# Twelve pieces of the down weights split behind the attention, with other orders on three engines after its last tile

**Trace summary.** How to read it: one execution, slowest core, us unless ns; L and a number is a source line. 1 busy time by engine, 2 the same in 40 slices (tenths; PEclk the granted TensorE clock), 3 DMA queues, 4 the chain that set the end, 5 groups by cost and what they waited for, 6 DMA issues and landing times. The chain is left out here.

```text
span 676.9 us, 17581 instructions
## 1 busy us (share of the span) xinstructions
PE 616.9 (91%) x5231; PEld 463.1 (68%) x5232; DVE 468.6 (69%) x1434; ACT 371.9 (55%) x777; POOL 332.5 (49%) x331
## 2 busy tenths in 40 slices
PE   5999999999988988888849999999999999999991
PEld 2666566666665656655527999999999999856660
DVE  4766768789899999999545666666666666556650
ACT  1698898678878778777524333333333333333330
POOL 2544575776767877676540333333333333432322
PEclk9999999999999999999869999999999999999997
DMA  7745632221221321210142333333333344443321
GB/s 221 302 145 222 206 101 65 79 80 40 79 79 49 104 78 48 65 41 33 62 134 59 64 65 65 62 62 62 62 62 62 62 63 72 63 64 57 56 32 23
DMA packets 42834, 56.79 MB, mean 84 GB/s; under 512 B 5488, under 2 KB 38128, under 8 KB 41744
## 3 DMA queue, kind: packets, MB, share of 16 engines
q0 software_dynamic: 13344, 17.97, 15.6%
q1 hardware_dynamic: 24880, 23.51, 12.1%
q10 hardware_dynamic: 4544, 14.48, 6.0%
HBM read 32.59 MB, written 23.35 MB: 83 GB/s over the span
## 5 line engine op out<-in xcount | busy, mean ns | idle before, releaser
L1463 POOL DMA_INDIRECT out<-attn,token_of x71 | 110.4, 1554 | 210.6 <-DVE attn L1281 157.5
L1792 PE MATMUL bank<-v_pad,up_sb 128*128 128x256 f16 x1344 | 155.6, 273 | 0.2 <-DVE v_pad L1286 0.2
L1792 PEld LDWEIGHTS bank<-v_pad,up_sb 128*128 x1344 | 131.3, 98 | 15.7 <-issue 0.7
L675 ACT ACTIVATE attn<-bank 128x512 f32<-128x512 f32 x128 | 66.1, 603 | 38.4 <-PE bank L1572 38.4
L1416 POOL DMA_INDIRECT routed_rows<-rows,slot_of x64 | 71.2, 1113 | 17.2 <-issue 15.3
L736 ACT ACTIVATE q_work<-bank,unscale 128x512 f32<-128x512 f32 x56 | 38.4, 687 | 73.0 <-PE bank L1792 72.9
L1293 DVE SCALAR_TENSOR_TENSOR attn<-bank,hid_scale,q_work 128x512 f32<-128x512 f32 x56 | 42.0, 751 | 49.1 <-PE bank L1792 49.1
L1758 PE MATMUL bank<-down_sb,phi 128*128 x448 | 75.1, 273 | 0.1
L1498 PE MATMUL bank<-wqk_sb,xT 128*128 128x512 f32 x128 | 63.1, 616 | 2.0 <-DVE rot_parts L875 1.4
L1758 PE MATMUL bank<-down_small,xT 128*128 x224 | 61.1, 273 | 0.0
L742 ACT ACTIVATE phi<-attn 128x512 f16<-128x512 f32 x56 | 35.0, 626 | 40.8 <-DVE attn L1293 40.8
(11 more groups left out here) (189 smaller groups left out, 1309.2 us busy)
## 6 DMA issues: line engine op xcount, KB each, us to landing
up_sb<-w_up ACTq DMA_DIRECT2D x8, 1024.0 KB, 5.2
rot_parts<-routed_rows SPq DMA_DIRECT2D x28, 260.0 KB, 3.3
xin<-x SPq DMA_DIRECT2D x32, 128.0 KB, 2.3
xT<-x_t SPq DMA_DIRECT2D x32, 128.0 KB, 3.2
down_sb<-w_down ACTq DMA_DIRECT2D x8, 512.0 KB, 6.8
out<-acc SPq DMA_DIRECT2D x32, 128.0 KB, 2.4
rot_parts<-routed_rows SPq DMA_DIRECT2D x15, 130.0 KB, 2.1
out<-attn,token_of POOLq DMA_INDIRECT x71, 3.9
```

What stands on the lines that cost most here:

```text
L675: nc.scalar.activation(attn[:, g, :, :], ps_scores[g][:, :], ACT.Relu).then_inc(attn_cut, 1)
L1463: pool.indirect_dma_start(out=out[:, :], out_offset=bass.IndirectOffsetOnAxis(ap=token_of[:, w, :], axis=0), in_=y[:, u, :], in_offset=Non ...
L1792: last = nc.tensor.matmul(dst[:, q * 2 * P:(q + 1) * 2 * P], w[:, part * PIECE + n0:part * PIECE + n0 + P], rows_T[:, b, c, :], start=c == ...
```

**Old kernel.**

| profiled execution | |
|---|---|
| its own time, and its span | 678.75 us, 676.9 us |
| PE busy in the span | 616.9 us (91%) |
| DVE busy | 468.6 us (69%) |
| ACT busy | 371.9 us (55%) |
| POOL busy | 332.5 us (49%) |
| PE busy from 340 to 352 us, behind the attention | 3.62 of 12 us, granted clock 0.64 |
| PE busy from 376 to 400 us, in the routed stage | 24.00 of 24 us, granted clock 1.00 |

**Task.**

```python
x = x + attn(layernorm(x), Wq, Wk, Wv, Wo)   # 16 heads of 16; rotary, phi = elu + 1
    # causal: Y_t = q_t (sum_{s<=t} k_s v_s^T) / max(q_t . sum_{s<=t} k_s, 1e-6)
x = x + ffn(layernorm(x), norm_scale, w_router, w_up, w_down)
    # rms_norm, scores = xn @ w_router.T, top 2 of 8 experts, softmax of the two
    # up: 256 -> 2 x 512, h = u * silu(gate); down: 512 -> 256; sum of both by weight
```

**Modification.** Before, the 48 pieces were shared out over the attention's steps 12 to 29, three, three and two per step. Now each of these steps takes two, and twelve (down pieces 4 to 15) are left: ACT and DVE split them behind the last attention tile and in the first steps of the routed stage. Besides, at the last tiles: ACT norms the rows, then takes the exponential of the routing weights, and only then writes the residual rows; DVE writes the weights of the last tile but one behind the statistics of the last tile; POOL writes the token numbers a step earlier, waiting for the earlier scatter from the same buffer and no longer for the normed rows. PE's products that bridge the wait are 20 and no longer 21.

```diff
-WARM, WARM_MORE = 21, 6
+WARM, WARM_MORE = 20, 6
...
         for k in range(tiles - 2 - FIRST_SPLIT):
-            splits_at.append(splits_at[-1] + (3, 3, 2)[k % 3])
-        assert splits_at[-1] == up_pieces + down_pieces
+            splits_at.append(splits_at[-1] + 2)
+        late_pieces = list(range(splits_at[-1], up_pieces + down_pieces))
+        assert len(late_pieces) == 12 and late_pieces[0] > up_pieces
...
# ScalarE
+                if n == tiles + 1:
+                    for p in late_pieces[0:2]:
+                        high_piece(p)
                 if alive(n - 2) and last_steps:
-                    second_norm(n - 2)
+                    normed_rows(n - 2)
                 if group_ended(n - 2) is not None and last_steps:
                     gap_exp(group_ended(n - 2))
+                if alive(n - 2) and last_steps:
+                    residual_rows(n - 2)
...
             nc.scalar.activation(unread[:, :], minus_half, ACT.Silu)
+            for p in late_pieces[2:8]:
+                high_piece(p)
+
+            def late_highs(t):
+
+                return {-1: late_pieces[8:11], 0: late_pieces[11:12]}.get(t, []) if isinstance(t, int) else []
...
                     pair_hidden_high(t, b, 1)
+                for p in late_highs(t):
+                    high_piece(p)
...
# VectorE
-                if ended2 is not None:
+                if ended2 is not None and n != tiles:
                     weights_of(ended2)
                 if n == tiles + 1:
                     tile_tables()
+                    low_piece(late_pieces[0])
                     spread_tables()
+                    for p in late_pieces[1:7]:
+                        low_piece(p)
...
                     variances(n)
+                if n == tiles:
+                    weights_of(ended2)
...
+            def late_lows(t):
+
+                return {-1: late_pieces[7:10], 0: late_pieces[10:12]}.get(t, []) if isinstance(t, int) else []
...
                     pair_hidden_low(t, b, 1)
+                for p in late_lows(t):
+                    low_piece(p)
...
# GpSimd
             def token_columns(g):
                 s, first = group_slots(g), group_starts[g]
-                pool.wait_ge(xn_ready, first + group_sizes[g])
+                for m in range(first, first + group_sizes[g]):
+                    if m >= XRING:
+                        pool.wait_ge(scattered[m % XRING], 32 * (m // XRING))
...
-                if ended2 is not None:
-                    token_columns(ended2)
+                if group_ended(n - 1) is not None:
+                    token_columns(group_ended(n - 1))
```

More of the change, by code:

```diff
@@ L419, in low_pieces_of @@
             own, before = pieces_of(n), pieces_of(n - 1)
-            return before[-1:] + own[:-1]
+            return before[-1:] + own[:-1] if n != tiles - 2 else before[-1:]
         def alive_pair(t):
@@ L615, in second_norm, with normed_rows @@
             def second_norm(n):
+                normed_rows(n)
+                residual_rows(n)
+            def normed_rows(n):
                 b, u, at3 = (n + 1) % 2, n % XRING, (n + 4) % XRING
@@ L620, in second_norm, with residual_rows @@
                     act.wait_ge(scattered[u], 32 * (n // XRING))
+                nc.scalar.activation(rows[:, u, 0:dim], xin[:, u, 0:dim], ACT.Identity,
+                                     bias=shift[:, b, 1:2], scale=inv3[:, at3, 2:3]).then_inc(xn_ready, 1)
+            def residual_rows(n):
+                b, u = (n + 1) % 2, n % XRING
                 if n >= RING:
                     act.wait_ge(acc_stored[n % RING], 16 * (n // RING))
-                nc.scalar.activation(rows[:, u, 0:dim], xin[:, u, 0:dim], ACT.Identity,
-                                     bias=shift[:, b, 1:2], scale=inv3[:, at3, 2:3]).then_inc(xn_ready, 1)
                 nc.scalar.activation(acc[:, n % RING, :], xin[:, u, 0:dim], ACT.Identity,
```

**Outcome.** Run time went down by 1.5%.

The changed kernel takes 666.70 us (median of 4 runs, 665.99 to 669.43) against 677.41 us for the kernel before: the ratio is 0.9851, with a 95% interval of 0.9823 to 0.9879. It is 10.7 us faster. The profiled execution has a span of 664.8 us, 12.1 us less than that of before.

A forecast was written before the change was run, and what follows sets the result against it. VectorE, busy 47.08 and 46.75 of 50 us between 200 and 300 us, was taken to bound the attention, TensorE close behind. Sum: 677.5 - 6.5 + 1.5 - 1 = 671.5 us, range 666.5 to 675.5 us.

The forecast's parts named there:

- The binding engine: Attention from step 12: VectorE nearly full, 47.08 and 46.75 of 50 us between 200 and 300 us; TensorE 44.91 and 44.76.
- The gain in the attention: Attention steps: lighter VectorE cuts TensorE's idle share to 6%, about 5 us from 200 to 320 us, 1 to 2 before.
- The cost behind the attention: Start of the routed stage: VectorE's idle 7.25 us holds about six of seven pieces, ScalarE's chained halves may delay rows; +1.5 us.
- The new orders: Behind the last attention tile: last residual no longer behind weights that waited 0.87 us, last scatter starts earlier; -1 us.
- The other half of the step: Behind the last attention tile: the last scatter starts earlier, counted within the -1 us for the reordering.
- the first term: Attention steps: time given back by VectorE's lighter load, taken as 6.5 us.
- the second: Start of the routed stage: time added by the pieces moved behind the attention, counted as +1.5 us.
- The route to a slower kernel: Attention waits from engine latency: only 1 us returns, chained pieces delay first routed pair 4 us; about 679.5 us; slower: chance 0.07.

**Why the prediction was right, and which terms were mis-sized.**

The main cause of the 10.7 us is the load of VectorE among the attention's steps. When instructions of the size of the twelve pieces were put back on VectorE alone, in the steps that they had left, the kernel took 675.73 us instead of 666.70 (0.9978 of the kernel before on its chip, against 0.9851), and 16 attention tiles took 163.08 us instead of 156.04 (163.67 before the change). Twelve instructions of ScalarE's size put back on ScalarE left it at 665.97 us. With the pieces moved and every order behind the last tile as before, the kernel took 667.52 us.

The forecast was 671.5 us, with 666.5 us as the lower end of its range: the direction and the engine were right, but the time lies only 0.2 us inside the range, and that it did not fall out is in part luck.

**The binding engine.** The prediction said that VectorE, busy for about 47 of 50 us, paced the attention, with TensorE close behind. That held: with 8.8 us less of VectorE's work in the 16 tiles (152.30 to 143.54 us busy) these became 7.6 us shorter, so 87% of what was taken off showed. Putting the work back on VectorE also lengthened GpSimd's, from 115.33 to 119.30 us busy in these tiles; TensorE shows no wait for GpSimd there, but the two were not tested apart.

**The gain in the attention, forecast at 6.5 us, was sized somewhat too small.** Its step was that TensorE's idle share from 200 to 320 us would fall from 10.3% to the 6% of an earlier stretch, for 5 us, with 1 to 2 us more before that. The share was about right: from 200 to 300 us it became 5.8%, and the ten tiles that end at 309.32 us before became 5.4 us shorter. The six tiles ahead of them gave 2.3 us, so the 16 tiles gave 7.6 us, 1.1 us more than the whole term. That the 6% came out was partly luck, since that earlier stretch itself held steps with three pieces. A more direct floor was there to read in the profile before: the plain steps with only two pieces took 9.18 and 9.27 us, with TensorE busy throughout, and most plain steps after the change are like them, while a step that also routes a group kept about 1 us of TensorE's idle time. The tiles behind these 16, which the forecast took in only to 320 us, were 2.4 us shorter in the profiled executions; 1.88 us of that were TensorE's clock, which had fallen in the profiled execution of before and not in the one after, and 0.5 us the new orders.

**The cost behind the attention, forecast at 1.5 us, was none.** The step was that 7.25 us of VectorE's idle time hold only about six of the seven pieces put there, at 1.28 us each, and that ScalarE's chained halves may hold up the first rows. But 1.28 us is the sum of two durations that overlap. Behind the attention the pieces started 0.86 us apart, and leaving all twelve out took 9.7 us off VectorE's busy time in the whole execution (469.5 to 459.8 us), not 15.4. When the first routed rows came, VectorE and ScalarE were already idle, for 1.95 and 1.63 us. The five pieces beside the first two routed pairs delayed VectorE's hidden products (the first one started 3.11 us after the first up product, 2.85 before) but not TensorE: from the first up product to the first down product it took 11.38 us, as before. With all late work left out the kernel took 667.55 us, no less.

**The new orders, forecast at 1 us, brought about 0.5 us in the profiles.** The last residual lost its wait of 0.87 us, as the forecast said, and the last attention tiles took 25.82 us, where they took 26.31 us with the pieces moved and the orders of before. The other half of the step, an earlier last scatter, bought nothing that shows: SyncE issued the load of the first routed pair 15.05 us after the last attention product instead of 15.52, but the first up product came 20.68 us after it instead of 20.70. The rows reached TensorE 3.51 us after that issue instead of 3.05, straight behind the last of the products that bridge the wait. With the orders of before the kernel took 667.52 us, 0.8 us more than the changed one, within the spread of the runs. Before the change this stretch took 21.20 us; why it is 0.5 us shorter with the pieces moved, under either orders, stays open.

The sum erred to the slow side by 4.8 us. In the profiles 1.1 us of that stand in the first term and 1.5 us in the second, and the orders were taken for 0.5 us too much. The remaining 2.7 us of the medians are not accounted for. In the profiled executions TensorE's clock (1.88 us) and a late scatter (1.5 us) stand there, and both come and go from one execution to the next.

The route to a slower kernel, that TensorE's waits came from latency between engines and not from VectorE's load, is ruled out by the run with work put back on VectorE: TensorE's waits for VectorE's routing product went from 2.7 us back to 7.5 us.

**What to carry to other kernels.**

When two engines run close to each other, move work off the fuller one even if the total stays: the gain is what is taken off until the next engine is full, and that floor is read from steps that already carry the lighter load, not from the mean of another stretch. Price the work by what it adds to the engine's busy time and not by the sum of its durations, which overlap. Work that nobody needs yet belongs into a later idle stretch of the same engine, if the deadline (here the first down products) lies behind it. To show which engine's load counts, put the load back on one engine at a time, as work that nothing waits for.

**What the runs showed of the hardware.**

The same VectorE instruction lasts longer beside GpSimd. The timeline of the kernel after, one attention step:

```profile
301.55 0.62 POOL L1410 TENSOR_TENSOR qn<-phi,rden 128x256 f32<-128x256 f32 x1
301.67 1.05 DVE L1156 SCALAR_TENSOR_TENSOR down_sb<-down_sb,w_scale 128x512 f16<-128x512 f32 x1
...
302.74 0.77 POOL L1393 TENSOR_TENSOR state<-state,state_add 128x256 f32<-128x256 f32 x1
302.85 0.69 DVE L878 TENSOR_SCALAR shift<-inv,moments 128x2 f32<-128x2 f32 x1
```

L1156 took 1.05 us while POOL ran, and 0.74 to 0.75 us behind the attention with POOL idle. L878, on two columns, took 0.69 us and ended at 303.54 us, just behind POOL's end at 303.51; where POOL was idle it took 0.14 us (321.65 us). The Trainium skill, page "SBUF — State Buffer", section "Who interferes with whom", says that a VectorE instruction with two inputs in SBUF contends with a GpSimd instruction that reads SBUF. It also says that of a VectorE instruction in a two-port mode and a GpSimd instruction the one that issues first holds the shared pair of ports for its whole length, and that the other is blocked completely. The trace does not show in which mode L878 ran; the second pair of rows comes near such a block: waiting until 303.51 us and then taking 0.14 us would have ended at 303.65, and the row ends at 303.54. In the first, full blocking until 302.17 us and then 0.74 us would have ended at 302.91, and the row ends at 302.72.

The shorter rows saved VectorE no time in all. By durations the twelve pieces went from 15.4 to 12.3 us, but the busy time of the whole execution did not fall; it was 468.6 us before (first section of the profile's page, for the kernel after, then without the late pieces, then with the work put back on VectorE):

```profile
PE 614.8 (92%) x5230; PEld 462.8 (70%) x5231; DVE 469.5 (71%) x1434; ACT 372.3 (56%) x777; POOL 331.7 (50%) x331
PE 614.1 (92%) x5230; PEld 462.6 (70%) x5231; DVE 459.8 (69%) x1410; ACT 364.4 (55%) x765; POOL 331.8 (50%) x331
PE 615.2 (91%) x5230; PEld 462.6 (69%) x5231; DVE 479.8 (71%) x1458; ACT 371.8 (55%) x777; POOL 335.3 (50%) x331
```

Twelve pieces behind the attention take 9.7 us of VectorE's busy time, and work of the same size among the attention's steps 10.3 us: 0.81 and 0.86 us each, much nearer to one another than the durations of 1.03 and 1.28 us.

TensorE's clock fell from its upper level (2.4 GHz, 1.00) to the lower one (1.2 GHz, 0.50) at about 323 us in the profiled execution of before, after TensorE had idled for 2.10 us behind two very short products. The kernel after and the four experiments idled for the same 2.10 us at the same place and kept 1.00. So the same wait can cost 1.88 us more or nothing. The runs without a trace bear it out in part: of eleven executions of the kernel before on one chip, the five with a mean granted clock of 0.986 or 0.987 took 675.37 to 676.73 us, the six with 0.981 to 0.984 took 676.78 to 678.73 us.
